# 64-row attention: narrow score tiles share a bank pair, and the order of scores, maxima and values within a slot

## The edit

The slots are listed anew. Per half (512 queries) of a group, the tiles of 384 and 128 columns share one bank pair in each of two score uses, and the tile of 256 columns puts both head pairs (m = 0, 1) into a single score use. For the maxima, the tile of 384 stays alone in its use, the tile of 256 fills one use with both head pairs, and the tile of 128 half of another. A group has 10 slots for 12, 18 score uses for 24 and 20 maxima uses for 24. The order in a slot becomes score, maxima, score, values, maxima; in a slot with one score use it is score, maxima, maxima, values. The small uses, the combining of expert rows and the copies of the sums move to the slots that answer to the old ones.

```diff
-        SLOTS = [(0, j, P * j, 512 - P * j) for j in range(4)] + [(1, j, max(512, P * j), min(512, SEQ - P * j)) for j in range(TB)]
+        def full(m, t):
+            return m, t, 0, 512
+
+        def score_slots(c):
+            own = 4 * c
+            return [(c, [[full(0, j)], [full(1, j)]]) for j in range(own + 1)] + \
+                   [(c, [[(m, own + 1, 0, 384), (m, own + 3, 384, 128)] for m in range(2)]),
+                    (c, [[(0, own + 2, 0, 256), (1, own + 2, 256, 256)]])]
+
+        def block_slots(c):
+            full_tiles = [3] if c == 0 else [7]
+            own = 4 * c
+            return [(c, [[full(0, i)], [full(1, i)]]) for i in full_tiles] + \
+                   [(c, [[(m, own + 2, 0, 384)] for m in range(2)]),
+                    (c, [[(m, own + 1 - n, 256 * m, 256 - 128 * n) for m in range(2)] for n in range(2)])]
+        SLOTS = score_slots(0) + score_slots(1)
+        BLOCKS = block_slots(0) + [(0, [[full(0, i)], [full(1, i)]]) for i in range(4, TB)] + block_slots(1)
         NS = len(SLOTS)
-        BLOCKS = [(3, 0), (2, 0), (1, 0), (0, 0), (4, 0), (5, 0), (6, 0), (7, 0), (7, 1), (6, 1), (5, 1), (4, 1)]
...
-                   ([("output", q - 1)] if x == 3 and q > 0 else []) + \
-                   ([("shift", q + 1, 0)] if x == 4 and q + 1 < NG else []) + \
-                   ([("latent", q + 2, 0)] if x == 7 and q + 2 < NG else [])
+                   ([("output", q - 1)] if x == 2 and q > 0 else []) + \
+                   ([("shift", q + 1, 0)] if x == 3 and q + 1 < NG else []) + \
+                   ([("latent", q + 2, 0)] if x == 6 and q + 2 < NG else [])
...
                     scores(q, x, 0)
                     if q + 1 < NG:
                         block(q + 1, x, 0)
+                    if len(SLOTS[x][1]) == 2:
+                        scores(q, x, 1)
+                    elif q + 1 < NG:
+                        block(q + 1, x, 1)
                     if x > 0:
                         values(q, x - 1)
                     elif q > 1:
                         values(q - 1, NS - 1)
-                    scores(q, x, 1)
-                    if q + 1 < NG:
+                    if len(SLOTS[x][1]) == 2 and q + 1 < NG:
                         block(q + 1, x, 1)
...
-                act.activation(prob1[:, x % 2, 2 * m:2 * m + 2, 0:width], banks[:, :, 0:width],
-                               ACT.Exp, scale=RANK ** -0.5).then_inc(exp1_done, 1)
+                if len(SLOTS[x][1]) == 2:
+                    act.activation(prob1[:, x % 2, 2 * n:2 * n + 2, :], banks, ACT.Exp, scale=RANK ** -0.5).then_inc(exp1_done, 1)
+                else:
+                    act.activation(prob1[:, x % 2, :, 0:256].rearrange("p (m a) t -> p m a t", m=2),
+                                   banks.rearrange("p a (m t) -> p m a t", m=2),
+                                   ACT.Exp, scale=RANK ** -0.5).then_inc(exp1_done, 1)
...
+                if len(pieces[n]) == 1:
+                    dve.tensor_reduce(maxima1[:, q % 2, :, m, column], banks[:, :, 0:width], AX.X, ALU.max).then_inc(aux_free, 1)
+                else:
+                    dve.tensor_reduce(maxima1[:, q % 2, :, :, column], banks.rearrange("p a (m t) -> p m a t", m=2)[:, :, :, 0:width],
+                                      AX.X, ALU.max).then_inc(aux_free, 1)
```

More of the change, by code:

```diff
@@ L1021, in two_layers @@
         shift_loaded = [S("shift_loaded0"), S("shift_loaded1")]
-        SLOTS = [(0, j, P * j, 512 - P * j) for j in range(4)] + [(1, j, max(512, P * j), min(512, SEQ - P * j)) for j in range(TB)]
+        def full(m, t):
[13 more added lines that the diff above has]
+        BLOCKS = block_slots(0) + [(0, [[full(0, i)], [full(1, i)]]) for i in range(4, TB)] + block_slots(1)
         NS = len(SLOTS)
-        BLOCKS = [(3, 0), (2, 0), (1, 0), (0, 0), (4, 0), (5, 0), (6, 0), (7, 0), (7, 1), (6, 1), (5, 1), (4, 1)]
-        PROLOGUE = ([("latent", 0, 0)] + [("block", 0, x, m) for x in range(4) for m in range(2)]
-                    + [("shift", 0, 0), ("latent", 0, 1)] + [("block", 0, x, m) for x in range(4, NS) for m in range(2)]
+        assert len(BLOCKS) == NS
+        PROLOGUE = ([("latent", 0, 0)] + [("block", 0, x, n) for x in range(3) for n in range(2)]
+                    + [("shift", 0, 0), ("latent", 0, 1)] + [("block", 0, x, n) for x in range(3, NS) for n in range(2)]
                     + [("shift", 0, 1), ("latent", 1, 0)])
@@ L1041, in all_uses @@
                 for x in range(NS):
-                    for m in range(2):
-                        yield "score", q, x, m
-                        if q + 1 < NG:
-                            yield "block", q + 1, x, m
+                    yield "score", q, x, 0
+                    if q + 1 < NG:
+                        yield "block", q + 1, x, 0
+                    if len(SLOTS[x][1]) == 2:
+                        yield "score", q, x, 1
+                    if q + 1 < NG:
+                        yield "block", q + 1, x, 1
                     yield from small_uses(q, x)
@@ L1105, in two_layers @@
                 m = 2 * (q - 2) if q <= NG - 2 else 2 * (q - 1)
-                for step, x in enumerate(((1, 2, 3, 5), (8, 9, 10, 11))[i]):
+                for step, x in enumerate(((1, 2, 4, 5), (6, 7, 8, 9))[i]):
                     COMBINES[q, x] = (m + 2 * i, step // 2, step % 2)
@@ L1165, in latent_heads, with block @@
                 mm.then_inc(lt_made if pooled(use) else aux_full, 1)
-            def block(q, x, m):
-                use = ("block", q, x, m)
+            def block(q, x, n):
+                use = ("block", q, x, n)
                 wait_for_banks(use)
-                i, c = BLOCKS[x]
-                if x in (0, 4) and m == 0:
-                    wait_for_latent(q, i // 4, False)
+                c, pieces = BLOCKS[x]
+                if x in (0, 3) and n == 0:
+                    wait_for_latent(q, x // 3, False)
@@ L1173, in block @@
                 b, _ = group_of(q)
                 first, _ = banks_of(use)
-                width = min(512, (i + 1) * P - 512 * c)
-                own = (i + 1) * P - 512 * c <= 512
                 halves = [slice(64 * half, 64 * half + 64) for half in range(2)]
-                for half, rows in enumerate(halves):
-                    mm = pe.matmul(PS[:, first + half, 0:width], lt_hi[rows, q % 2, i // 4, m, (i % 4) * P:(i % 4 + 1) * P],
-                                   lat_hi[rows, b * SEQ + c * 512:b * SEQ + c * 512 + width], start=True, stop=not own)
@@ L1181, in block @@
[L1181 to L1186, removed]
+                for m, i, at_col, width in pieces[n]:
+                    own = i // 4 == c
+                    for half, rows in enumerate(halves):
+                        mm = pe.matmul(PS[:, first + half, at_col:at_col + width],
+                                       lt_hi[rows, q % 2, i // 4, m, (i % 4) * P:(i % 4 + 1) * P],
+                                       lat_hi[rows, b * SEQ + c * 512:b * SEQ + c * 512 + width], start=True, stop=not own)
+                    if own:
+                        for x2 in range(2):
+                            for half, rows in enumerate(halves):
+                                skip = 64 if half != x2 else 0
+                                mm = pe.matmul(PS[:, first + half, at_col + width - P + skip:at_col + width],
+                                               ident16[x2][rows, :], query_mask[x2][rows, skip:], start=False, stop=(x2 == 1))
@@ L1197, in turn_shift, with scores @@
                              identh[:]).then_inc(aux_full, 1)
-            def scores(q, x, m):
-                use = ("score", q, x, m)
+            def scores(q, x, n):
+                use = ("score", q, x, n)
                 wait_for_banks(use)
-                c, j, lo, width = SLOTS[x]
-                if x in (0, 4) and m == 0:
+                c, pieces = SLOTS[x]
+                if x in (0, 3) and n == 0:
                     wait_for_latent(q, c, True)
@@ L1207, in scores @@
                 first, _ = banks_of(use)
-                keys, queries = slice(b * SEQ + j * P, b * SEQ + (j + 1) * P), slice(lo - 512 * c, lo - 512 * c + width)
-                own = lo == j * P
                 halves = [slice(64 * half, 64 * half + 64) for half in range(2)]
[L1211 to L1214, removed]
@@ L1215, in scores @@
-                if own:
-                    for x2 in range(2):
-                        for half, rows in enumerate(halves):
-                            cols = P if half != x2 else 64
-                            mm = pe.matmul(PS[:, first + half, 0:cols], ident16[x2][rows, :], key_mask[x2][rows, 0:cols],
-                                           start=False, stop=(x2 == 1))
+                for m, j, at_col, width in pieces[n]:
+                    keys, queries = slice(b * SEQ + j * P, b * SEQ + (j + 1) * P), slice(512 - width, 512)
+                    own = j // 4 == c
```

(60 more changed lines are left out.)

## The computation

```python
latent = einsum('btc,rc->btr', hidden, basis_w)                # rank 64
head_mats = 0.5 * (core + core.T)[None] / H + centered         # one 64x64 matrix per head
lt = einsum('btr,hrs->bhts', latent, head_mats)
att = einsum('bhts,bus->bhtu', lt, latent) / sqrt(64)
att = where(causal, att, -inf); att = softmax(att)
v = (hidden @ v_w.T + v_b).reshape(B, T, 16, 8).transpose(0, 2, 1, 3)
y = (att @ v).transpose(0, 2, 1, 3).reshape(B, T, C) @ o_w.T + o_b
```

## Baseline

| | before |
|---|---|
| timed runs, median | 1369.3 us |
| the profiled execution's own time | 1371.56 us |
| span of the profile | 1369.8 us |
| mean granted TensorE clock | 0.946 |
| TensorE (PE) busy | 1179.5 us, 86% |
| VectorE (DVE) busy | 875.0 us, 64% |
| ScalarE (ACT) busy | 709.2 us, 52% |
| second attention, groups 1 to 15 | about 755 to 1348 us |
| one group, from output transpose to output transpose | 1006.54 to 1046.42 us |

### Profiler output for the unedited kernel

The page is one execution under the profiler, slowest core; times in us unless marked ns, Lnnn a source line. Parts: engine busy times, 40 slices in busy tenths (PEclk is TensorE's granted clock), DMA queues, the critical chain, the costliest instruction groups (busy, mean ns, idle before and its releaser), DMA issues.

```text
span 1369.8 us, 33524 instructions
## 1 busy us (share of the span) xinstructions
PE 1179.5 (86%) x11723; PEld 694.2 (51%) x11724; DVE 875.0 (64%) x1745; ACT 709.2 (52%) x1343; POOL 428.8 (31%) x397
## 2 busy tenths in 40 slices
PE   4768699999894836769999999999999999999997
PEld 4546567777563512246776444444444444444445
DVE  6745467787475887736666566666666666666633
ACT  4445366666442612535555555555555555555554
POOL 1067634444476027720000122222211222222220
PEclk9889899999997956989999999999999999999998
DMA  9522112111112001412221000000000000000002
GB/s 293 228 88 88 46 53 57 56 56 46 35 52 78 8 14 49 134 51 61 61 61 53 6 10 10 10 10 9 10 2 10 10 9 11 9 10 2 18 17 62
DMA packets 66260, 64.80 MB, mean 47 GB/s; under 512 B 11984, under 2 KB 57624, under 8 KB 66032
## 3 DMA queue, kind: packets, MB, share of 16 engines
q1 hardware_dynamic: 55632, 37.16, 9.2%
q0 software_dynamic: 10528, 26.23, 5.9%
HBM read 33.86 MB, written 29.23 MB: 46 GB/s over the span
## 4 chain that ended last, share of the span: by engine, by line
PE 60%; POOL 11%; issue 9%; DVE 8%; ACT 7%; DMA 2%; DVEq 1%; SPq 0%; ACTq 0%; POOLq 0%
PE PS L1213 17%; PE PS L1235 10%; POOL slots_in L343 10%; PE PS L507 10%; ACT arena L1339 6%; PE PS L1179 4%; PE PS L530 4%; PE PS L518 3%; PE PS L532 2%; PE PS L495 1%; DVE maxima L1412 1%; PE PS L1246 1%; PE PS L1219 1%; POOL arena L361 1%; DMA arena<-slots_out,slot 1%
## 5 line engine op out<-in xcount | busy, mean ns | idle before, releaser
L1412 DVE TENSOR_REDUCE maxima<-PS 128x2 f32<-128x1024 f32 (+3 forms) x384 | 366.0, 958 | 205.0 <-PE PS L1185 140.8
L1339 ACT ACTIVATE arena<-PS 128x1024 f32<-128x1024 f32 (+3 forms) x384 | 306.3, 811 | 271.4 <-PE PS L1219 164.1
L1213 PE MATMUL PS<-arena 64*128 64x512 f16 (+3 forms) x2304 | 254.6, 327 | 17.7 <-ACT arena L1339 11.1
L1504 POOL CAST arena<-arena 128x1024 f16<-128x1024 f32 x27 | 28.0, 1038 | 536.7 <-ACT arena L1327 536.7
L343 POOL DMA_INDIRECT slots_in<-XN,slot x128 | 136.8, 1069 | 148.4 <-DVE slot L867 100.3
L1213 PEld LDWEIGHTS PS<-arena 64*128 64x128 f16 x2304 | 85.0, 94 | 188.0 <-issue 96.4
L507 PE MATMUL PS<-weights,xeT 128*128 x852 | 164.9, 331 | 4.1 <-ACT xeT L655 0.6
L1235 PE MATMUL PS<-arena 128*32 128x512 f32 (+3 forms) x1536 | 163.9, 499 | 3.8 <-ACT arena L1339 3.7
L1179 PE MATMUL PS<-arena 64*128 64x512 f16 (+3 forms) x768 | 130.7, 338 | 39.1 <-DVE arena L1403 15.6
L1213 PE MATMUL PS<-arena,shift_unit 64*128 64x512 f16 (+3 forms) x768 | 125.9, 325 | 0.0
L530 PE MATMUL PS<-weights,arena 103*128 (+1 forms) x497 | 98.5, 274 | 8.2 <-DVE ye L961 7.1
(11 more groups left out here) (178 smaller groups left out, 1904.0 us busy)
## 6 DMA issues: line engine op xcount, KB each, us to landing
slots_in<-gat POOLq DMA_DIRECT2D x2, 4608.0 KB, 21.0
xe<-slots_in SPq DMA_DIRECT2D x142, 64.0 KB, 1.8
slots_out<-ye SPq DMA_DIRECT2D x142, 64.0 KB, 1.5
arena<-in_w_in SPq DMA_DIRECT2D x4, 816.0 KB
arena<-in_b_in SPq DMA_DIRECT2D x1, 3264.0 KB, 18.0
arena<-in_w SPq DMA_DIRECT2D x4, 704.0 KB
X<-in_x SPq DMA_DIRECT2D x4, 512.0 KB, 6.3
slots_in<-XN,slot POOLq DMA_INDIRECT x128
```

Of the source, the lines that this page charges most:

```text
L1213: mm = pe.matmul(PS[:, first + half, 0:width], left[rows, keys] if n < 3 else left[rows, :], right[rows, q % 2, c, m, queries], start=(n = ...
L1339: act.activation(prob1[:, x % 2, 2 * m:2 * m + 2, 0:width], banks[:, :, 0:width], ACT.Exp, scale=RANK ** -0.5).then_inc(exp1_done, 1)
L1412: dve.tensor_reduce(maxima1[:, q % 2, :, m, column], banks[:, :, 0:width], AX.X, ALU.max).then_inc(aux_free, 1)
```

## On the chip

Run time went down by 2.6%.

The changed kernel took 1332.99 us (median of 4 runs, 1330.15 to 1336.57) against 1368.85 us for the kernel before: a ratio of 0.9738, 95% interval 0.9712 to 0.9764, or 35.9 us less. The profiled execution took 1333.74 us, its span is 1332.0 us, the mean granted clock 0.947.

A forecast was written before the change was run, and what follows sets the result against it. TensorE was taken as the bound. Per group, order +1.1 us, packing -2.1 and fewer value batches -0.2 net 1.2 us saved: 17 us over fourteen groups, 1 more at the ends, giving 1352 us (8 in 10: 1338 to 1368).

The forecast's parts named there:

- TensorE sets the pace, its columns and matmuls stay the same, and what can move is its waiting for bank pairs.: Second layer's attention after the experts: TensorE busy 114.69 of 120 us; only its waiting for three bank pairs can change.
- The packed narrow slots give 2.1 us a group (six waits of 0.35), fewer values batches 0.2.: Narrow slots: 3.12 us values to values where columns want 2.75; packing saves 2.1 us a group, two fewer value batches 0.2.
- The new order costs 1.1 us a group.: Second score use waits for VectorE: 0.2 us more in each of four full slots, 0.3 beside transposed shifts and masks.
- The first and last groups give 1 us.: First and last attention groups: 1 us saved, beyond the 17 us over the fourteen groups that also compute maxima.
- The strongest way to the other side: Short slots held by issue and masks: packing returns 0.4 us, order costs 1.1; 1379 us; slower by over 0.2% given 0.14.

## Looking back

### Why the prediction was wrong

The measured cause of the gain is the packing. With the packed pieces and the old order the kernel took 1337.44 us against 1369.25, 31.8 us less; the whole change, 1332.99 against 1368.85, is 35.9 us less; with the new order alone the kernel took 1374.97 against 1369.25. The forecast was 1352 us.

In what follows a use is one filling of a pair of PSUM banks by TensorE: a score use is read out by ScalarE's exponential, a maxima use by VectorE's maximum. Three pairs take turns, so a use waits for the read-out of the use three places before it. A slot holds the score and maxima uses of one tile of keys (after the packing, of up to two) and the values of the slot before; it is full when the tile meets 512 queries, and narrow for 384, 256 and 128. A seam is where one slot follows another. Fifteen groups of slots run after the experts, fourteen of them with maxima.

- **TensorE sets the pace, its columns and matmuls stay the same, and what can move is its waiting for bank pairs.** Right: the matmuls are 11723 in both kernels, and a group went from 39.89 to 37.69 us with a granted clock of 1.00 in both from 755 to 1300 us.
- **The packed narrow slots give 2.1 us a group (six waits of 0.35), fewer values batches 0.2.** Right in sum: with the packing alone a group took 2.26 us less. When the exponentials of the narrow tiles were cut to 128 columns in the old slots, and nothing else changed on TensorE, a group took 1.05 us less: so about half is ScalarE's read-out of a narrow tile showing behind the matmuls of a narrower one. The rest was not isolated by a run. By the starts of the matmuls in the kernel before, the six waits were 0.24, 0.30 and 0.36 us in one half of a group and 0.15, 0.30 and 0.36 in the other, 1.7 and not 2.1; the values give 0.3 (batches of 512, 384, 256 and 128 columns take 1.00, 0.79, 0.57 and 0.36 us, 2.72 a half; packed they are 1.00, 1.00 and 0.57), and two seams fewer between values and scores about 0.1 each. That adds up to 2.2.
- **The new order costs 1.1 us a group.** This is the step that failed. It was added up from 0.2 us in each of four full slots and 0.3 in the slots beside the transposed shifts and masks. The wait itself was there, and of the size forecast: where one full slot follows another, values to values went from 3.48 to 3.68 us, and the wait was VectorE's: from the maxima use's first matmul at 1072.30 to the next use of the pair at 1074.01 it is 1.71 us, 1.49 behind the issue of 0.22, where 1.44 was reckoned. But it came at two seams and not at four: before the first of the four full slots stands the transposed shift, behind the last the latent's matmuls, 0.87 us. And a gain was overlooked at the slot with the transposed shift: before, the next score use stood there for the exponential just issued, with only a maxima use and the small transpose between:

```profile
1010.22 0.23 PE L1195 MATMUL PS<-identh,shift 128*32 128x128 f16 x1
1011.20 0.82 PE L1213 MATMUL PS<-arena 64*128 64x512 f16 x6 [0.74 <-ACT arena L1339]
```

In the changed kernel the values are between, and two short waits are left, for ScalarE and then for VectorE:

```profile
1068.72 0.23 PE L1215 MATMUL PS<-identh,shift 128*32 128x128 f16 x1
...
1069.02 0.82 PE L1234 MATMUL PS<-arena 64*128 64x512 f16 x6
1069.67 0.38 PE L1234 MATMUL PS<-arena,shift_unit 64*128 64x512 f16 x2
1070.12 0.39 PE L1198 MATMUL PS<-arena 64*128 64x512 f16 x2
```

From the small transpose to the score use it was 0.98 us and is 0.30; the maxima use after it now starts 0.23 us late (1070.12, where 1069.67 and 0.22 of issue make 1069.89). So 0.45 us is won here, and 0.41 lost at the two seams. The net of the order on packed slots is a cost of 0.06 us a group (37.69 with it, 37.63 without), not of 1.1. Over fourteen groups that is some 15 us of the 19 by which the forecast was too high; most of the rest is in the next point.
- **The first and last groups give 1 us.** Too little: 1.4 us up to the first output transpose and 3.1 from the last but one to the last. In the last group there are no maxima, and in the old order the values come only one score use behind the one whose exponential they need. The timeline of the last group, two full slots before:

```profile
1326.38 1.07 PE L1235 MATMUL PS<-arena 128*32 128x512 f32 x8 [0.26 <-ACT arena L1339]
...
1329.53 1.06 PE L1235 MATMUL PS<-arena 128*32 128x512 f32 x8 [0.26 <-ACT arena L1339]
```

and after:

```profile
1292.10 1.07 PE L1258 MATMUL PS<-arena 128*32 128x512 f32 x8
...
1294.93 1.07 PE L1258 MATMUL PS<-arena 128*32 128x512 f32 x8
```

3.15 us a slot became 2.83: the values waited for the last exponential of the slot before, and now a second score use is between. The packing alone gave 1.7 of the 3.1 us here, and none of the 1.4 up to the first transpose (12.3 us with the packing alone and with the order alone, 11.9 before, 10.6 with both). So what the new order earned beside the packing it earned at the two ends, not in the groups between. How much that is, is less sure: 1332.99 for 1337.44 us is 4.4, but the intervals of the two ratios overlap (0.9712 to 0.9764, 0.9751 to 0.9784), and from the first score after the experts to the last output transpose the traces give 556.1 for 558.4 us, 2.4.
- **What stays open.** In the profiled executions the attention behind the experts also began 2.6 us earlier (752.67 for 755.24), but the changed kernel with the old order put back in two slots, which has the same maxima and nearly the same first group, began at 755.14; so this was not put down to the change.
- **The strongest way to the other side**, that the short slots are held by issue and masks and packing returns only 0.4 us a group, did not happen (it was 2.26): between the packed slots the chain has no read-out but the one behind the transposed shift that was there before, and matmuls of 128 columns followed each other without a pause.

### What to carry to other kernels

When uses of different width rotate through few bank pairs, compare the read-out of the wider one with the matmuls of the narrower ones that run meanwhile: packing narrow pieces into a full pair evens both out, and is worth the waits even where not one matmul goes away. "Vectorize PSUM access across multiple tiles in same bank", says the Trainium skill, TensorEngine Tiling (Array Packing), section PSUM Bottleneck; this case agrees: two tiles share a pair and one read-out, and that gave 31.8 us of 1369.

To cost a new order, write out for each use which earlier use's read-out it needs and what work now stands between, for every seam separately, the small uses included: the same move cost 0.2 us at each of two seams and won about 0.4 at a third. And test the two parts of a change together as well as apart: the order alone cost 0.80 us a group, on packed slots 0.06.

### What the runs showed of the hardware

The read-outs have a fixed part that packing saves too. By the groups of the kernel before in the steady stretch (VectorE 424, 691, 959 and 1226 ns for 256, 512, 768 and 1024 columns; ScalarE 384, 597, 811 and 1024), 256 columns more cost 267 and 213 ns, so about 157 and 170 ns are left over at no columns. The Trainium skill, VectorE: DVE Perf Modes, section on the TRN2 errata, gives 120 and 172 cycles beside the columns for a read from PSUM, 125 and 143 ns at its clocks of 0.96 and 1.2 GHz; the measured parts are some 30 ns more. A maximum over a rearranged view with four rows a partition took no longer than the plain one: 1227 ns for 1226.
